# A four-layer graph network: attention values as f16 pairs, scores from the projection, values of three heads made inside the attention

## The edit

The `step`, mask and value layouts change. V is one f16 tensor with high and low part for either side (the low part multiplied by 2048); a power of four is put into the positive mask byte through a pattern `pat` for each neighbour and head, and fp8e4 becomes fp8e5. The two score vectors are folded into eight more columns of the weights, so the projection yields the scores. The maxima over partitions go through TensorE in place of GpSimd. `stage_values3` goes; head 0's values are made at the start of the attention, those of heads 1 to 3 during heads 0 to 2. From head number 3 on VectorE makes three of the 32 `step` tiles of a head.

```diff
-F8 = mybir.dt.float8e4
+F8 = mybir.dt.float8e5
+XW = D + 2 * H
     # aggregation 2, maximum of k2
-                pool.wait_ge(top_part, 1)
-                pool.partition_all_reduce(k_top_all[:], k_top[:], P, RMAX).then_inc(top_done, 1)
+                pe.transpose(ps[0:1, 7, 0:P], k_top[:], net.ident[:]).then_inc(top_turned, 1)
+                pe.wait_ge(top_done, 2)
+                pe.matmul(ps[:, 7, P:P + 1], net.ones4[0:1, :], k_one[:], start=True, stop=True)
     # aggregation 2, scores
-                    dve.wait_ge(prod_ready, 2 * row.b + 3)
-                    for v, to in enumerate((net.s_src, net.s_dst)):
-                        c.step(dve.tensor_reduce(tiles(to, row).rearrange("p t h -> p (t h)"), ...
+                    dve.wait_ge(resident, row.b + 1)
+                    c.step(dve.tensor_copy(
+                        net.s_all[:, :, ds(TB * row.b, TB)].rearrange("p v t h -> p t v h"),
+                        ps[:, 5:5 + TB, D:XW].rearrange("p t (v h) -> p t v h", v=2)))
...
     # attention, ScalarE
+            for i in range(4):
+                values_hi(i)
                     for j in range(QJ):
...
+                        if not on_vector(n, k, j):
+                            last = act.activation(step[:, g % 2, :, j], strips(s_bc[:, h % 2]), ACT.Sign, ...
+                    if n < H - 1 and k in (2, 5):
+                        values_hi(first_unit[n + 1] + k // 4)
     # attention, VectorE
+            def values(i):
...
+                    dve.scalar_tensor_tensor(v2_tiles(i)[:, pn], WhX[:, a:z, h], LOW, ...
+            def values_lo(i):
...
+                    dve.scalar_tensor_tensor(V[:, h, a:z, pn, 1], V[:, h, a:z, pn, 0], -LOW, v2_tiles(i)[:, pn], ...
-                dve.tensor_tensor(split(m_pos), step[:, g % 2]..., mask, ALU.bitwise_and).then_inc(pos_ready, 1)
-                dve.tensor_tensor(split(m_neg), split(m_pos), mask, ALU.bitwise_xor).then_inc(neg_ready, 1)
+                if on_vector(n, k, QJ - 1):
...
+                    dve.tensor_scalar(step[:, g % 2, :, QJ - 1], strips(s_bc[:, h % 2]), net.s_less[:, jt:jt + 1, h], -1.0,
+                                      ALU.is_gt, ALU.mult).then_inc(own_step, 1)
+                for j in range(QJ):
+                    last = dve.scalar_tensor_tensor(
+                        m_pos[:, slot, :, j].bitcast(U32), step[:, g % 2, :, j].bitcast(U32),
+                        net.pat[:, jt, h].bitcast(U32), M[:, k, :, j].bitcast(U32), ALU.bitwise_and, ALU.bitwise_and)
+                dve.scalar_tensor_tensor(
+                    words(m_neg[:, slot]), words(step[:, g % 2]), net.full[:].bitcast(U32), words(M[:, k]),
+                    ALU.bitwise_xor, ALU.bitwise_and).then_inc(neg_ready, 1)
     # attention, TensorE: 195 + 130 columns become 130 + 130
-                pe.matmul(ps[:, t, 0:POS], m_pos[:, slot, j, part].bitcast(F8),
-                          V_pos[:, h, k * QJ + j].rearrange("p q f -> p (q f)"), start=go, stop=stop)
+                pe.matmul(ps[:, t, 0:W2], m_pos[:, slot, t // 2, j, part].bitcast(F8),
+                          V[:, h, jt, 0].rearrange("p q f -> p (q f)"), start=go, stop=stop)
     # order of the attention on VectorE
+            c = powers()
+            for i in range(2):
+                values(i)
+            for i in range(4):
+                values_lo(i)
+                if i < 2:
+                    values(i + 2)
+            row_factors(c)
             for n, (b, h) in enumerate(heads):
                 for k in range(nq):
                     masks(n, b, h, k)
+                    if n < H - 1:
+                        i = first_unit[n + 1] + k // 4
+                        if k in (1, 4):
+                            values(i)
+                        if k in (3, 6):
+                            values_lo(i)
     # SyncE, scores of the next head
-                    sp.wait_ge(step_ready, (n - 1) * nq)
+                    sp.wait_ge(pos_ready, (n - 1) * nq)
                     load_scores(net, sp, b, h)
```

More of the change, by code:

```diff
@@ L54 @@
 LIFT2 = 96
-LIFT3 = 4.0
+LIFT_NEG = 4.0
+LIFT_POS = 3.0
+KLOW = -14.0
+LN4_HI = 1.38671875
+LN4_LO = 2.0 * LN2 - LN4_HI
+LOW = 2048.0
 IB = 1024
@@ L59 @@
 SLOTS = 4
-JOINS = 6
+JOINS = 5
+XW = D + 2 * H
 KB = 1024
@@ L182, in project @@
             for a, w in ((xt_hi, net.w_hi), (xt_hi, net.w_lo), (xt_lo, net.w_hi)):
-                last = pe.matmul(out, a[:, t, c, :], w[:, c, :], start=(n == 0), stop=(n == 3 * DC - 1))
+                last = pe.matmul(out, a[:, t, c, :], w[:, c, cols], start=(n == 0), stop=(n == 3 * DC - 1))
                 n += 1
@@ L349, in stage_aggregate @@
         prod = net.take("prod", [P, 2, TB, D], F32)
+        wa = net.take("wa", [P, DC, 2, H], F32)
+        k_one = net.take("k_one", [1, 1], F32)
+        assert net.at - net.arena <= net.AT_MASK
         net.start(net.AT_WH)
@@ L435, in _ @@
                 load_first_strip(net, sp, 2)
+            if kind == 2:
+                for k in range(net.NT // QJ):
+                    load_mask(net, sp, 0, k)
             keep(Row(nb // 2 - 1, 1))
@@ L453, in products @@
                 at_least(pool, scored, b * SC)
[L454 to L463, removed]
+                at_least(pool, vlo_ready, b)
+                pool.tensor_tensor(v32[:, :, 0:D], h[:], net.a2_bc[:].broadcast_to([P, TB, D]), ALU.mult)\
+                    .then_inc(prod_ready, 1)
             def values(row):
@@ L486, in _ @@
                         products(Row(pair, par))
-                        if kind == 1:
-                            values(Row(pair, par))
+                        values(Row(pair, par))
         @blk.scalar
@@ L720, in scores, with score_weights @@
                 else:
-                    dve.wait_ge(prod_ready, 2 * row.b + 3)
-                    for v, to in enumerate((net.s_src, net.s_dst)):
-                        c.step(dve.tensor_reduce(tiles(to, row).rearrange("p t h -> p (t h)"),
-                                                 prod[:, v].rearrange("p t (h f) -> p (t h) f", h=H), AX.X, ALU.add))
+                    dve.wait_ge(resident, row.b + 1)
+                    c.step(dve.tensor_copy(
+                        net.s_all[:, :, ds(TB * row.b, TB)].rearrange("p v t h -> p t v h"),
+                        ps[:, 5:5 + TB, D:XW].rearrange("p t (v h) -> p t v h", v=2)))
                 assert c.n == SC
+            def score_weights():
+                dve.wait_ge(const_in, 16)
+                dve.wait_ge(ones_ready, 32)
+                for v in range(2):
+                    dve.tensor_tensor(prod[:, v], y[:], a3_bc[:, v:v + 1].broadcast_to([P, DC, D]), ALU.mult)\
+                        .then_inc(wa_ready, 1)
+                dve.wait_ge(wa_ready, 2)
+                dve.tensor_reduce(wa[:].rearrange("p c v h -> p v c h"),
+                                  prod[:].rearrange("p v c (h f) -> p v c h f", h=H), AX.X, ALU.add)\
+                    .then_inc(wa_ready, 1)
             def values_lo(row):
@@ L741, in block @@
                     split(row, k)
+                    if before == 0 and kind == 2 and k == WEIGHTS - 1:
+                        score_weights()
                     if before == 0 and k == WEIGHTS:
@@ L832, in project_block @@
                 at_least(pe, resident, row.b)
-                project(pe, net, 5, xt_hi, xt_lo).then_inc(projected, 1)
+                if kind == 2:
+                    at_least(pe, scored, row.b)
+                project(pe, net, 5, xt_hi, xt_lo, kind == 2).then_inc(projected, 1)
             def block(row, before=True):
@@ L1057, in load_scores, with stage_attend @@
     sp.dma_start(net.s_bc[:, h % 2], net.s_src_rows[b, h:h + 1].broadcast_to([P, IB])).then_inc(net.s_in[h % 2], 16)
-def stage_values3(net, s_rows):
-    nc, nt = net.nc, net.NT
-    WhX = net.WhX
-    net.start(net.AT_V3)
[L1068 to L1076, removed]
+def stage_attend(net, x_old, out, s_rows):
+    nc, nt, ps = net.nc, net.NT, net.ps
+    nib = net.N // IB
+    nq = nt // QJ
+    M, m_in, s_in, s_bc, WhX = net.M, net.m_in, net.s_in, net.s_bc, net.WhX
+    G = nt // 2
+    net.start(net.AT_V3)
+    V = net.take("V", [P, H, nt, 2, 2, FH], F16)
+    net.start(net.AT_MASK + net.size(M.shape, U8))
+    step = net.take("step", [P, 2, IB // RB, QJ, RB], I8)
+    m_pos = net.take("m_pos", [P, SLOTS, IB // RB, QJ, RB], U8)
+    m_neg = net.take("m_neg", [P, SLOTS, IB // RB, QJ, RB], U8)
+    v2 = net.take("v2", [P, 2, G, FH], F32)
+    x_even = net.take("x_even", [P, IT, D], F32)
+    assert net.at - net.arena <= net.AT_WH
+    net.start(net.AT_WH)
+    x_odd = net.take("x_odd", [P, IT, D], F32)
+    xblk = (x_even, x_odd)
+    net.start(net.size(V.shape, F16))
+    u = net.take("u", [P, IT, 2, FH], F32)
+    stats = net.take("stats3", [P, IT, 6], F32)
+    mv = net.take("mv3", [P, IT, 2], F32)
+    sd, rs, r1, rd = (net.take(name, [P, IT], F32) for name in ("sd3", "rs3", "r13", "rd3"))
+    assert net.at - net.arena <= net.AT_MASK
```

(135 more changed lines are left out.)

250 lines of the change are left out of this document (134 added, 116 removed).

## What the kernel has to compute

```python
Wh = einsum('nd,hdo->nho', x, W)                 # 4096 x 4 heads x 64
s_i, s_j = einsum('nho,ho->nh', Wh, a_src), einsum('nho,ho->nh', Wh, a_dst)
e = leaky_relu(s_i[:, None, :] + s_j[None, :, :], 0.2)
attention = softmax(where(mask[:, :, None], e, -inf), axis=1)
x = layernorm(x + einsum('ijh,jho->iho', attention, Wh).reshape(n, 256))
```

## Where the time went without the edit

| | us |
|---|---|
| median of 3 runs | 2570.24 (2569.08 to 2571.4) |
| the profiled execution, its own time | 2571.27 |
| its span in the trace | 2569.5 |
| TensorE busy in the span | 2383.8 (93%) |
| VectorE busy | 1808.3 (70%) |
| ScalarE busy | 1016.2 (40%) |
| GpSimd busy | 130.9 (5%) |
| from 1850 to 1920 us: TensorE / VectorE / GpSimd busy | 1.92 / 48.50 / 35.23 |
| from 2100 to 2300 us: TensorE / VectorE / ScalarE busy | 187.94 / 143.33 / 172.13 |

### Profiler output for the unedited kernel

How to read it: one execution, slowest core, us unless ns; L and a number is a source line. 1 busy time by engine, 2 the same in 40 slices (tenths; PEclk the granted TensorE clock), 3 DMA queues, 4 the chain that set the end, 5 groups by cost and what they waited for, 6 DMA issues and landing times. The chain is left out here.

```text
span 2569.5 us, 49909 instructions
## 1 busy us (share of the span) xinstructions
PE 2383.8 (93%) x18439; PEld 2130.8 (83%) x18439; DVE 1808.3 (70%) x3496; ACT 1016.2 (40%) x1120; POOL 130.9 (5%) x106
## 2 busy tenths in 40 slices
PE   8999998999999999999999996999709999999897
PEld 7888887888888888878888885888609999999897
DVE  5888884666666666667666665888686767677676
ACT  4444443000000000005555551000049979889794
POOL 0000001000000000000111111111150000000000
PEclk9999998999999999999999997999859999999999
DMA  5788883000000001006665652223210120211100
GB/s 188 245 255 257 253 248 98 9 9 17 9 17 9 17 9 41 0 8 193 198 204 186 197 167 68 89 90 96 82 57 25 56 78 26 76 59 51 59 10 18
DMA packets 240700, 242.39 MB, mean 94 GB/s; under 512 B 11878, under 2 KB 238504, under 8 KB 240552
## 3 DMA queue, kind: packets, MB, share of 16 engines
q1 hardware_dynamic: 240552, 240.47, 30.3%
HBM read 206.80 MB, written 33.62 MB: 94 GB/s over the span
## 5 line engine op out<-in xcount | busy, mean ns | idle before, releaser
L809 PE MATMUL ps<-S,hi 128*128 128x512 f32 x1984 | 702.9, 397 | 9.5 <-DVE lo L597 9.5
L1372 PE MATMUL ps<-V_pos,m_pos 128*128 128x195 bf16 x4096 | 596.0, 251 | 100.4 <-DVE m_neg L1289 75.6
L962 DVE SCALAR_TENSOR_TENSOR acc<-ps,node,acc 128x256 f32<-128x256 f32 x1024 | 444.5, 479 | 238.3 <-PE ps L1027 203.6
L1374 PE MATMUL ps<-V_neg,m_neg 128*128 128x130 f16 x4096 | 595.6, 223 | 0.0
L811 PE MATMUL ps<-S,lo 128*128 128x256 f32 x2048 | 570.3, 281 | 0.0
L1264 ACT ACTIVATE step<-s_bc,s_less 128x1024 int8<-128x1024 f32 x512 | 535.4, 1134 | 62.9 <-DMA s_bc<-s_rows 34.9
L1372 PEld LDWEIGHTS ps<-V_pos,m_pos 128*128 128x128 fp8e4 x4096 | 403.5, 99 | 103.3 <-DVE m_neg L1289 101.5
L809 PEld LDWEIGHTS ps<-S,hi 128*128 128x128 f32 x1984 | 373.4, 188 | 93.8 <-issue 5.9
L1374 PEld LDWEIGHTS ps<-V_neg,m_neg 128*128 128x128 fp8e4 x4096 | 405.5, 99 | 0.0
L1027 PE MATMUL ps<-w2hi,HT_lo 128*128 128x512 f32 x1024 | 398.4, 389 | 0.0
L1027 PE MATMUL ps<-w2lo,HT_hi 128*128 128x512 f32 x1024 | 398.4, 389 | 0.0
(11 more groups left out here) (142 smaller groups left out, 1792.2 us busy)
## 6 DMA issues: line engine op xcount, KB each, us to landing
raw<-in_adj_t SPq DMA_DIRECT2D x256, 512.0 KB, 4.5
mask<-m SPq DMA_DIRECT2D x128, 128.0 KB, 2.9
raw<-mask SPq DMA_DIRECT2D x128, 128.0 KB, 2.1
M<-mask SPq DMA_DIRECT2D x32, 512.0 KB, 4.0
x<-xn SPq DMA_DIRECT2D x48, 256.0 KB, 5.3
w2raw<-in_w SPq DMA_DIRECT2D x32, 256.0 KB, 2.9
xr<-x SPq DMA_DIRECT2D x32, 256.0 KB, 4.0
s_bc<-s_rows SPq DMA_DIRECT2D x16, 512.0 KB, 4.7
```

Source lines behind the costliest of these rows:

```text
L809: pe.matmul(ps[:, bank, :], hi[:, k % RING, j, part], S[:, jt, :], start=go, stop=False)
L962: dve.scalar_tensor_tensor(acc[:, n], ps[:, n % 8, k * D:(k + 1) * D], node[:, n, ds(2 * q + k, 1)], acc[:, n], ALU.mult, ALU.add).then_in ...
L1372: pe.matmul(ps[:, t, 0:POS], m_pos[:, slot, j, part].bitcast(F8), V_pos[:, h, k * QJ + j].rearrange("p q f -> p (q f)"), start=go, stop=stop)
L1374: return pe.matmul(ps[:, t, POS:POS + NEG], m_neg[:, slot, j, part].bitcast(F8), V_neg[:, h, k * QJ + j].rearrange("p q f -> p (q f)"), st ...
```

## A guess before measuring

It took VectorE and ScalarE, with two step buffers between them, to pace the attention after the change. Savings 44 + 10 + 3 + 22 - 10 + 12 = 81 us gave about 2489, lowered to 2483 us for cheaper masks; range 2440 to 2515.

## On the chip

The edit saved 2.4% of the run time.

The kernel after takes 2507.4 us (median of 4 runs, 2506.84 to 2508.95) where the kernel before took 2570.27 us in the same comparison: a ratio of 0.9756, 95% interval 0.974 to 0.9773, or 62.9 us less. The span of the profiled execution is 2504.7 us.

The account below looks back on a forecast made before the run.

Parts of the forecast that it names:

- Ahead of the attention: Before the attention's first step: fewer values save 44 us, GpSimd's maximum at aggregation 2's start 10, fewer VectorE reductions there 3.
- Little of TensorE's fifth reaches the end: Attention: TensorE falls from 596 to 477 us, but VectorE and ScalarE then pace a head at about 34 us, from 36.
- Blocks 2 to 4 gain 22 us: Attention after the first block: a block should take 150 us in place of 157.7, 22 us saved in three blocks.
- The first block loses 10 us: First attention block: making the values of heads 1 to 3 there costs 10 us.
- The score loads stay: Attention: the score loads ScalarE waits for, 34.9 us in all, stay, since their order on SyncE is the same.
- The end gains 12 us: End of the attention: 12 us gained, since TensorE no longer lags four buffers behind.
- VectorE's own steps cost 1.2 us each: Attention: VectorE gets three steps a head, each priced at 1.2 us by the mask's row.
- The way to slower: Attention: VectorE's masks and steps take half as long again, starved TensorE clocks lower; head 44 us, end near 2590; slower 0.03.
- the 6 us given to the masks: Attention masks: they may cost less than assumed, so the forecast was lowered from about 2489 to 2483 us.

## Review

### Why the prediction was right in its sum and its direction, and where it was off

The main cause of the measured outcome: the gain of 62.9 us was won ahead of the attention, whose first step starts 68.8 us earlier (1856.6 us in place of 1925.4). Most of it is the making of the values, which takes 11.2 us there for one head in place of 57.4 us for four: 46.2 us less, of which 27.5 us are the number of heads, as a run with all values made ahead shows, and the rest is the new format and its engines, not run apart. The attention itself gained nothing: 648.1 us from the first step to the end in place of 644.1 us. Its pace had gone over from TensorE to ScalarE and VectorE.

The prediction said 2483 us within 2440 to 2515; 2507.4 us came out. Term by term:

- *Ahead of the attention: 44 us at its start, 10 us at the start of aggregation 2, 3 us within it, 57 us in all.* It was 57.2, 2.6 and 9.0 us, 68.8 us in all. At the attention's start the mechanism is right and the size too small: from the last projection to the first step it takes 16.8 us where 25 was said, and took 73.9 us before where 69 was said. Of the 57.2 us, 46.2 are the values, 7.3 the top score, and 3.7 the scores that the projection now yields. For the top score GpSimd had to change from the score products to its reduction; with both maxima on GpSimd again, but without those products, the way to the first step was 1.4 us shorter still, and of the 9.0 us that this run took more (2516.4 us) none lay there. The values of three heads, moved into the attention, are worth 10.0 us net: with all values made ahead again the kernel took 2517.4 us. At the start of aggregation 2 the maximum became 4.8 us shorter and not 10, and the stage ahead ended 2.2 us later. Within aggregation 2 the work taken off VectorE gave three times what was said: TensorE's wait for its rows fell from 11.5 to 5.3 us. That these two terms add up to 11.6 us where 13 was said is luck.
- *Little of TensorE's fifth reaches the end, because ScalarE and VectorE with two step buffers between them then pace a head, at about 34 us.* Right: heads in mid-block, the third and fourth of blocks 2 to 4, take 34.5 us. With 195 columns again the kernel took 2526.2 us, so the cut from 195 to 130 was worth 18.8 us, where some 90 us would have come back had TensorE paced. A third step buffer, with one mask buffer less, brought these heads to 31.4 to 32.5 us and the kernel to 2486.7 us: the coupling of the two engines is what is left. TensorE's busy time fell to 516 us and not to 477, since its clock fell too; off the path this cost nothing.
- *Blocks 2 to 4 gain 22 us.* They gained 8.8 us. The step that was mis-sized is VectorE's work on the masks, which the prediction did not price anew; it even lowered the sum by 6 us because the masks might cost less. They cost more: four operations of 256 words take 1.67 us where one of 1024 took 1.22 us. With one plain mask operation in their place, powers left out, the kernel took 2477.0 us and these blocks 442.1 us, so the powers of four in the mask bytes cost 30.5 us. This and the 18.8 us of the narrower product are each the price of one change taken out of the whole, and their difference is not the price of the pair, which no run takes out together. The first head of these blocks, with the normalization, went from 46.6 to 49.1 us.
- *The first block loses 10 us to the values of heads 1 to 3.* The mechanism is right, the size half: it lost 20.3 us. With the values made ahead it was 18.4 us shorter, with the plain mask 7.0 us shorter.
- *The score loads stay.* Right: ScalarE waited 34.9 us for them before and waits 39.0 us now.
- *The end gains 12 us, since TensorE no longer lags.* It gained 7.5 us (29.0 to 21.5); with 195 columns the tail was 27.6 us, so it is the lag.
- *VectorE's own steps cost 1.2 us each.* They cost 0.75 us (`TENSOR_SCALAR step<-s_bc,s_less 128x1024`), and they decide about blocks 2 to 4: with all steps on ScalarE the kernel took 2524.4 us and these blocks 481.4 us, more than the 473.8 us before the change.
- *The way to slower, a lower clock of a starved TensorE.* The granted clock of a block, a mean of stretches at 1.2 and at 2.4 GHz, did fall from 0.97 to about 0.90, with TensorE idle 25 us of 155; its products still fitted into the pace of the other two, since VectorE did not wait for it in that stretch.

In the traces: 68.8 - 20.3 + 8.8 + 7.5 = 64.8 us, the difference of the two spans. The forecast was 57 - 10 + 22 + 12 = 81 us, and 87 with the 6 us given to the masks. So the sum came within its range in part by luck: the start gave 12 us more than was said, and the attention 28 us less.

### What to carry to other kernels

Where three engines are close, a cut on the one that paces is worth only the distance to the next two: here a fifth of TensorE's columns was worth 18.8 us, and the VectorE work that came with the cut cost 30.5 us, each taken out alone. Price an operation that is cut into pieces by its pieces, and where two engines are coupled ask for a further buffer between them: one more step buffer was worth 20.7 us, about as much as the narrower product. Work moved from a serial stretch into a paced loop is not free there: of 27.5 us taken from the start, some 17 us came back in the loop.

### What the runs showed of the hardware that was not expected

GpSimd's reduction over partitions takes 0.38 us itself, but it started 7.9 to 9.1 us after GpSimd's last instruction, with no instruction to show for it, when GpSimd had done elementwise work before, and 0.36 us after a fill when it had done nothing but fill memory since its last reduction. Counted from when its input was ready, the longer starts are 5.7 to 8.8 us. The way back costs as much: the first elementwise operation after a reduction waited 7.69 us in the kernel before, and in the run that ends GpSimd's work with a reduction the first operation other than a fill waited 7.90 us at the program's start, in place of 0.24 us. Because of that wait the program's first product came 5.6 us later; that it is carried over from the execution before is inferred. The Trainium skill, "GPSIMD Engine Reference", section "Instruction dispatch", says that the first call to a freshly loaded GpSimd kernel pays an instruction-memory load of approximately 6 us that the profile does not show as an instruction. The traces agree in kind, with 7.7 to 9.1 us between the two instructions, and here the wait came at each change between elementwise work and a reduction.

The comparison of 1024 f32 scores with a scalar into int8 took 0.75 us on VectorE, where the AND of 1024 words from two tensors took 1.22 us. The Trainium skill, "VectorE: DVE Perf Modes", section "What auto-detection actually checks", says that an operation with a single source may run at two elements a cycle where source and destination lie in SBUF and their outermost dimensions fit; the row agrees in direction.
